# Attention scores of eight-channel heads from two float32r pieces, two heads in the two halves of the tensor engine's rows

## The diff under test

q and k are split into two float32 pieces (the upper 12 significant bits by a bit mask, and the rest) and multiplied as float32r. The 4 products of pieces take 32 rows, the shift one more, so a head fits in 64 rows, and two heads lie in the two halves of the partitions. A step is now a pair of heads, one tile of keys and one half of the queries: still two matmuls of 512 columns, one for each head, each in its own 64 rows. The exponential writes the two halves of its result to two heads. In the stage before, `p0` writes the whole q or k, `rest` masks it and `p2` subtracts; the second casts (`p1`), and the pieces of the shift (`sp0`, `sp1`, `sp2`) are gone. The stored pieces are 2 of float32 where they were 3 of bf16, and a group is loaded in 18 transfers where it was 19. The transposes and sparse products of the side work are cut into halves that stand behind two successive scores; the first of the halves of `turn_out` moves from behind step 8 to behind step 7.

```diff
-PIECES = 3
+PIECES = 2
+HIGH_BITS = -(1 << 12)
+ONE_BITS = 127 << 23
 SHIFT_ROW = PIECES * PIECES * DH
-PACK_ROWS = SHIFT_ROW + PIECES
+PACK_ROWS = SHIFT_ROW + 1
+HALF_ROWS = 64
...
-        self.q_pack = [a.sb("q_pack0", [P, 4, T], BF16)]
-        self.k_pack = [a.sb("k_pack0", [P, 4, T], BF16)]
+        self.q_pack = [a.sb("q_pack0", [P, 2, T])]
+        self.k_pack = [a.sb("k_pack0", [P, 2, T])]
...
+        heads = lambda of: of.rearrange("b (pair two d) t -> two d (b pair) t", two=2, d=DH)
+        at = slice(group * 32, group * 32 + 32)
+        for head in range(2):
+            base = head * HALF_ROWS
+            for i in range(PIECES):
+                for j in range(PIECES):
+                    rows = slice(base + (i * PIECES + j) * DH, base + (i * PIECES + j + 1) * DH)
+                    for pack, of, n in ((q_pack, q, i), (k_pack, k, j)):
+                        sp.dma_start(pack[rows], heads(of[one, n, at])[head]).then_inc(self.packs_loaded[half], 16)
...
-                def left(b, n):
...
-                        dve.scalar_tensor_tensor(
-                            out=rest[:, n], in0=slot_of(*key)[:], scalar=g.bias((B_Q1, B_K1)[n]), in1=pieces[n][:, b % 2, 0], op0=ALU.add, op1=ALU.subtract
-                        ),
...
+                def high(b, n):
+                    dve.wait_ge(whole_ready, nth("p0", b, n))
+                    dve.tensor_scalar(
+                        pieces[n][:, b % 2, 0].bitcast(I32), pieces[n][:, b % 2, 1].bitcast(I32), HIGH_BITS, None, ALU.bitwise_and
+                    ).then_inc(high_ready[n], 1)
+
+                def low(b, n):
+                    dve.wait_ge(high_ready[n], b + 1)
+                    whole = pieces[n][:, b % 2, 1]
+                    dve.tensor_tensor(whole, whole, pieces[n][:, b % 2, 0], ALU.subtract).then_inc(low_ready[n], 1)
...
-                def second(b, n):
-                    wait_kept(act, QK[n], b)
-                    act.activation(pieces[n][:, b % 2, 1], rest[:, n], ACT.Copy).then_inc(second_ready, 1)
...
-PE_AT = (0, 4, 8, 11, 15, 19, 23)
-ACT_AT = (3, 8, 14, 22, 12, 20)
+PE_AT = (0, 4, 7, 8, 11, 12, 15, 16, 19, 20, 23, 24)
+ACT_AT = (3, 8, 14, 22, 13, 21)
...
-                            kt, j = n // 4, n % 4
+                            kt, pair, c = n // 4, n // 2 % 2, n % 2
...
-                            act.activation(probs[:, kt % 2, j, :], scores_ps[n % 2][:], ACT.Exp, scale=SCALE1).then_inc(exp_done, 1)
+                            act.activation(
+                                probs[:, kt % 2, 2 * pair : 2 * pair + 2, c * 512 : c * 512 + 512],
+                                scores_ps[n % 2][:].rearrange("p (h t) -> p h t", h=2),
+                                ACT.Exp,
+                                scale=SCALE1,
+                            ).then_inc(exp_done, 1)
...
-                    for c in range(2):
+                    for head in range(2):
+                        rows = slice(head * HALF_ROWS, head * HALF_ROWS + HALF_ROWS)
                         ins = pe.matmul(
-                            scores_ps[n % 2][:, c * 512 : c * 512 + 512],
-                            k_pack[group % 2][:, j, kt * P : kt * P + P],
-                            q_pack[group % 2][:, j, c * 512 : c * 512 + 512],
+                            scores_ps[n % 2][:, head * 512 : head * 512 + 512],
+                            k_pack[group % 2][rows, pair, kt * P : kt * P + P].bitcast(F32R),
+                            q_pack[group % 2][rows, pair, c * 512 : c * 512 + 512].bitcast(F32R),
                             start=True,
                             stop=True,
                         )
...
-                def turn_weights(b, group, t, number):
-                    free(number)
-                    pe.wait_ge(w_ready, b * GROUPS + group + 1)
-                    for n in range(NT):
+                def turn_weights(b, group, t, number, part):
+                    if part == 0:
+                        free(number)
+                        pe.wait_ge(w_ready, b * GROUPS + group + 1)
+                    for n in halves(part):
                         ins = pe.transpose(misc[:, n * P : n * P + P], e[:, t, n * P : n * P + P], g.ident[:])
-                    ins.then_inc(misc_made, 1)
+                    if part == 1:
+                        ins.then_inc(misc_made, 1)
...
+                            for part in range(2):
+                                side |= {
+                                    PE_AT[2 + part]: lambda part=part: turn_out(*prev, use(*prev, 2), part),
+                                    PE_AT[4 + part]: lambda part=part: turn_weights(*prev, 0, use(*prev, 3), part),
+                                    PE_AT[6 + part]: lambda part=part: sparse_values(*prev, 0, part),
+                                    PE_AT[8 + part]: lambda part=part: turn_weights(*prev, 1, use(*prev, 5), part),
+                                    PE_AT[10 + part]: lambda part=part: sparse_values(*prev, 1, part),
+                                }
```

More of the change, by code:

```diff
@@ L1 @@
-import struct
 from contextlib import ExitStack
@@ L13 @@
 BF16 = mybir.dt.bfloat16
+F32R = mybir.dt.float32r
 I32 = mybir.dt.int32
@@ L1503, in __init__ @@
     def __init__(self, nc):
-        self.q = nc.dram_tensor("q_pieces_dram", [B, PIECES, C, T], BF16, kind="Internal").ap()
-        self.k = nc.dram_tensor("k_pieces_dram", [B, PIECES, C, T], BF16, kind="Internal").ap()
-        self.shift = nc.dram_tensor("shift_pieces_dram", [B, PIECES, HEADS, T], BF16, kind="Internal").ap()
+        self.q = nc.dram_tensor("q_pieces_dram", [B, PIECES, C, T], F32, kind="Internal").ap()
+        self.k = nc.dram_tensor("k_pieces_dram", [B, PIECES, C, T], F32, kind="Internal").ap()
+        self.shift = nc.dram_tensor("shift_dram", [B, HEADS, T], F32, kind="Internal").ap()
         self.h = nc.dram_tensor("h1_dram", [B, NT, P, C], F32, kind="Internal").ap()
@@ L1534, in load_packs, with pads @@
         half = group % 2
[L1535 to L1544, removed]
+        q_pack, k_pack = self.q_pack[half][:].bitcast(I32), self.k_pack[half][:].bitcast(I32)
+        q, k, shift = (of.bitcast(I32) for of in (scratch.q, scratch.k, scratch.shift))
+        heads = lambda of: of.rearrange("b (pair two d) t -> two d (b pair) t", two=2, d=DH)
[7 more added lines that the diff above has]
+                        sp.dma_start(pack[rows], heads(of[one, n, at])[head]).then_inc(self.packs_loaded[half], 16)
+            sp.dma_start(
+                q_pack[base + SHIFT_ROW : base + PACK_ROWS],
+                shift[one, group * 4 : group * 4 + 4].rearrange("b (pair two) t -> two b pair t", two=2)[head],
+            ).then_inc(self.packs_loaded[half], 16)
+    def pads(self, pool, half, ready, done):
+        for c in range(2):
+            rows = slice(c * HALF_ROWS + SHIFT_ROW, c * HALF_ROWS + HALF_ROWS)
+            for i, (pack, value) in enumerate(((self.q_pack, 0), (self.k_pack, ONE_BITS))):
+                pool.memset(pack[half][rows].bitcast(I32), value).then_inc(ready, 1)
+                pool.wait_ge(ready, done + 2 * c + i + 1)
     def load_sparse_q(self, sp, scratch, one, group, t):
@@ L1567 @@
 pick.0 cols center.0 center.1 norm.0 comb.2 pick.1 norm.1 turn.0 pick.2 colk turn.1 stats.2 ht.0 vrow pick.3 ht.1 q.0 rowk sqk.1 p0.0.0 pick.4
[L1568 to L1574, removed]
+square.0.0 sv.1 skk.1 rest.0.0 pick.5 skc.1 k.0 sqd.1 k.1 p0.0.1 p2.0.0 sqout.1 rstd.2 square.0.1 svk.1 qkout.0.0 q.1 p0.1.1 heads rest.0.1 square.1.1
+sv.0 center.2 src.0 nk.0 p0.1.0 p2.0.1 square.1.0 rest.1.1 qkout.0.1 rest.1.0 v.0 svk.0 pick.6 srcout.0 norm.2 p2.1.0 nq.0 p2.1.1 qkout.1.0 pick.7
+kmax.0 qkout.1.1 vk.0 turn.2 bound.0 vout.0 v.1 src.1 root.0 sqk.0 comb.3 ht.2 pads srcout.1 vk.1 q.2 skk.0 vout.1 v.2 p0.2.0 square.2.0 stats.3 k.2
+vk.2 vout.2 p0.2.1 rest.2.0 square.2.1 shift.0 rest.2.1 rstd.3 p2.2.0 src.2 center.3 qkout.2.0 sqd.0 norm.3 srest.0 sqout.0 sv.2 p2.2.1 turn.3 skc.0
+qkout.2.1 sqk.2 ht.3 srcout.2 svk.2 shout.0 k.3 skk.2 skc.2 q.3 p0.3.1 sqd.2 square.3.1 v.3 sqout.2 p0.3.0 rest.3.1 square.3.0 nk.1 vk.3 rest.3.0
+vout.3 first p2.3.1 nq.1 src.3 kmax.1 qkout.3.1 sv.3 bound.1 sqk.3 svk.3 srcout.3 root.1 shift.1 skk.3 p2.3.0 sqd.3 qkout.3.0 srest.1 sqout.3 skc.3
+shout.1
 """
@@ L1593 @@
 QK = ("q", "k")
-THIRDS_ON_POOL = ()
 EARLY = 2
@@ L1695, in combine_and_project @@
         h_t = a.sb("h_t", [P, 2, T])
-        pieces = [a.sb(f"{x}_pieces", [P, 2, PIECES, T], BF16) for x in QK]
-        rest = a.sb("rest", [P, 2, T])
+        pieces = [a.sb(f"{x}_pieces", [P, 2, PIECES, T]) for x in QK]
         square = a.sb("square", [P, 2, 2, T])
@@ L1701, in combine_and_project @@
         shift_rows = a.sb("shift_rows", [P, T])
-        bound, shift_rest = shift_rows[0:NORM_ROWS, :], shift_rows[64 : 64 + NORM_ROWS, :]
-        shift_bf16 = a.sb("shift_pieces", [P, 2, T], BF16)
-        shift_p = [shift_bf16[at : at + NORM_ROWS, i, :] for at, i in ((0, 0), (64, 0), (64, 1))]
```

(119 more changed lines are left out.)

51 lines of the change are left out of this document (8 added, 43 removed).

## The program it belongs to

```python
b, s, d = src.shape                      # 4, 1024, 128
qkv = src @ in_proj_w.T + in_proj_b
q, k, v = jnp.split(qkv, 3, axis=-1)     # each to (b, 16 heads, s, 8)
...
scores = jnp.einsum('bhqd,bhkd->bhqk', q, k) / math.sqrt(dh)
attn = jax.nn.softmax(scores, axis=-1)
ctx = jnp.einsum('bhqk,bhkd->bhqd', attn, v)
...
QK = jnp.einsum('bqr,bkr->bqk', Q, K) / math.sqrt(R)     # R = 64
aw = jax.nn.softmax(QK, axis=-1)
topv, topi = jax.lax.top_k(aw, kk)                       # kk = 204
...
sparse_output = jnp.einsum('bqk,bkd->bqd', sparse_attn, V)
fused = sig * dense_output + (1.0 - sig) * sparse_output
```

## Where the time went without the edit

| | before |
|---|---|
| median of 3 executions | 1460.23 us (1459.78 to 1463.63) |
| the profiled execution, its own time | 1464.92 us |
| span in the profile | 1463.2 us |
| PE busy | 1245.1 us (85%) |
| VectorE busy | 1051.1 us (72%) |
| ScalarE busy | 962.2 us (66%) |
| mean granted TensorE clock | 0.939 |

### Profiler output for the unedited kernel

The page is one execution under the profiler, slowest core; times in us unless marked ns, Lnnn a source line. Parts: engine busy times, 40 slices in busy tenths (PEclk is TensorE's granted clock), DMA queues, the critical chain, the costliest instruction groups (busy, mean ns, idle before and its releaser), DMA issues. The chain is left out here.

```text
span 1463.2 us, 26682 instructions
## 1 busy us (share of the span) xinstructions
PE 1245.1 (85%) x8042; PEld 726.4 (50%) x8121; DVE 1051.1 (72%) x2935; ACT 962.2 (66%) x1419; POOL 410.4 (28%) x458
## 2 busy tenths in 40 slices
PE   6999589999855798999989899898999976989970
PEld 4877489989633132333323233232333335768960
DVE  5655476776685588889888798887898863896232
ACT  4565433333674787888878788887887842877530
POOL 5338776464571100000000000000000000057775
PEclk8999799999887899999999999999999986999995
DMA  9900033233256323212323213322122005012433
GB/s 271 240 1 30 30 92 114 71 90 93 70 181 171 45 39 43 33 31 34 40 45 42 35 24 41 39 43 46 18 34 39 8 4 160 16 55 68 125 99 88
DMA packets 121521, 100.55 MB, mean 69 GB/s; under 512 B 11378, under 2 KB 99920, under 8 KB 121360
## 3 DMA queue, kind: packets, MB, share of 16 engines
q1 hardware_dynamic: 107674, 78.76, 24.3%
q0 software_dynamic: 8192, 16.79, 4.2%
q10 hardware_dynamic: 5542, 3.56, 1.0%
HBM read 56.74 MB, written 42.34 MB: 68 GB/s over the span
## 5 line engine op out<-in xcount | busy, mean ns | idle before, releaser
L2423 ACT ACTIVATE probs<-scores_ps 128x1024 f32<-128x1024 f32 x512 | 506.7, 1026 | 109.6 <-PE scores_ps L2443 107.3
L2443 PE MATMUL scores_ps<-q_pack,k_pack 128*128 128x512 bf16 x946 | 281.2, 386 | 54.5 <-ACT probs L2423 20.9
L2460 PE MATMUL pv_ps<-probs,v_pad 128*32 128x512 f32 x2048 | 274.9, 609 | 1.1 <-ACT probs L2423 1.1
L2615 DVE TENSOR_SCALAR_CACHE_REDUCE junk<-sparse_scores,at 128x1024 f32<-128x1024 f32 x192 | 245.6, 1279 | 6.9
L2443 PEld LDWEIGHTS scores_ps<-q_pack,k_pack 128*128 128x128 bf16 x1024 | 70.4, 98 | 342.9 <-ACT probs L2423 215.0
L2340 POOL COPY v_pad<-v 128x256 f32<-128x256 f32 (+1 forms) x16 | 6.2, 400 | 467.8 <-PE pv_ps L2460 467.6
L1380 ACT ACTIVATE hidden_experts<-pre_experts 128x512 f32<-128x512 f32 x94 | 59.3, 631 | 108.5 <-DVE pre_experts L1314 76.7
L1402 PE MATMUL up_ps_experts<-x_t_experts,up_weights_now_experts 128*128 128x128 f32 x752 | 104.6, 283 | 5.6 <-DVE up_weights_now_experts L1309 4.1
L1402 PEld LDWEIGHTS up_ps_experts<-x_t_experts,up_weights_now_experts 128*128 128x128 f32 x752 | 92.6, 194 | 10.5 <-DVE up_weights_now_experts L1309 7.1
L1409 PE MATMUL down_ps_experts<-weights_t,hidden_experts 128*128 x736 | 97.2, 275 | 0.0
L2460 PEld LDWEIGHTS pv_ps<-probs,v_pad 128*32 128x32 f32 x2048 | 40.5, 108 | 112.1 <-issue 109.7
(11 more groups left out here) (403 smaller groups left out, 2271.2 us busy)
## 6 DMA issues: line engine op xcount, KB each, us to landing
q_pack<-q_pieces_dram SPq DMA_DIRECT2D x135, 64.0 KB
k_pack<-k_pieces_dram SPq DMA_DIRECT2D x135, 64.0 KB
expert_rows_dram<-zeros SPq DMA_DIRECT2D x1, 6400.0 KB, 22.0
x_rows_experts<-expert_rows_dram SPq DMA_DIRECT2D x25, 256.0 KB
expert_rows_dram<-y_rows_experts SPq DMA_DIRECT2D x46, 128.0 KB
q_pieces_dram<-q_pieces_prep SPq DMA_DIRECT2D x12, 256.0 KB, 3.1
k_pieces_dram<-k_pieces_prep SPq DMA_DIRECT2D x12, 256.0 KB, 4.0
expert_rows_dram<-zeros SPq DMA_DIRECT2D x1, 2560.0 KB, 17.3
```

Source lines behind the costliest of these rows:

```text
L2423: act.activation(probs[:, kt % 2, j, :], scores_ps[n % 2][:], ACT.Exp, scale=SCALE1).then_inc(exp_done, 1)
L2443: ins = pe.matmul(scores_ps[n % 2][:, c * 512 : c * 512 + 512], k_pack[group % 2][:, j, kt * P : kt * P + P], q_pack[group % 2][:, j, c * ...
L2460: ins = pe.matmul(pv_ps[32 * j : 32 * j + 32, c, :], v_pad[:, group % 2, kt, j, :], probs[:, kt % 2, j, c * 512 : c * 512 + 512], start=(k ...
L2615: step(dve.tensor_scalar(junk[:], s[:, t, :], at[:, t : t + 1], None, ALU.is_ge, ALU.add, accum_out=count[:, t : t + 1]))
```

## Measured

The kernel needs nearly the same time, 0.41% more.

The changed kernel takes 1464.43 us (median, 1461.34 to 1469.0) where the kernel before takes 1459.05 us (1453.74 to 1463.95) beside it: a ratio of 1.0041, 95% interval 1.0026 to 1.0055. It is 0.4% slower; 1410 us were forecast.

What follows compares the result with a forecast made beforehand. TensorE's order was taken to set the pace in `attend`, with VectorE and ScalarE as floors close below. From 1460 us, 43 us for 16 groups and 7 us for the stage before were taken off: 1410 us, range 1368 to 1446.

Steps and rivals of the forecast that it cites:

- 2.7 us less per group: In `attend`, a group was to fall from 44.4 to 41.7 us, which is 43 us over 16 groups.
- two row halves run side by side: Sparse scores in `attend`: four records needed about 1.06 us, the cost of one product if the halves run together.
- float32r passes as bf16 does: Score matmuls in `attend`: if so, a step saves some 0.2 us, 6.4 us of PE per group.
- strongest way to a slower kernel: Scores in `attend`: float32r passing like float32, a pair 1.06 us instead of 0.49, about 1640 us; slower overall given 0.11.
- The saving of 6.4 us per group: TensorE's score matmuls in `attend`: some 0.2 us saved per step, 6.4 us of PE per group.
- The wait for VectorE: Transpose of the heads' output in `attend`, one step earlier, still waits behind the copy of pv, 1.6 us per group.
- The clock: TensorE's granted clock in `attend`: the forecast gave it no term.
- halved side work stalls ScalarE less: Side work in `attend`: cut in halves, it was to stall ScalarE less; no separate size given.
- The 7 us for the stage ahead: Stage before `attend`: eight casts fewer on ScalarE and some VectorE passes fewer, 7 us saved as much waits on transfers.
- VectorE and ScalarE form a floor close below: In `attend`, VectorE's 38.2 us and ScalarE's 37.5 us per group lie close below PE's 40.8 us.

## Looking back

### Why the prediction was wrong

Main cause of the kernel being slower: with cheaper scores, TensorE's granted clock fell to half behind the pauses in its work, above all behind the wait before the transpose of the heads' output. The attention ran 65 us at half clock, against 21 us before. With redundant score matmuls in the pause ahead of that transpose, which add about 30 us of work, the changed kernel took 1438.5 us instead of 1464.4, and the half-clock time went back to 20 us. The same filling in the kernel before gave 1455.3 us against 1457.9, no difference beyond its interval. So the clock cost the changed kernel some 22 us (1.7% less the 0.2% of the control), and without that loss the change is worth 16 us: 0.9867 against 0.9979 of the time before. Each of the two is known to about 6 us. Between the first and the last copy of pv in the profiles, which leaves out what varies ahead of the attention, the filling won 17.4 us in the changed kernel and 3.6 in the kernel before: 14 us lost to the clock and 8 us won by the change make the 5.5 us by which that stretch is longer. The half-clock time agrees: between the same copies the filling took away 44 us of it in one kernel and 14 in the other, and half of the difference, an estimate of the work lost, is 15 us.

The distance to the forecast has a larger part. 2.7 us less per group were forecast, 40 us over the 15 intervals between these copies. Even between the two filled kernels, which both ran nearly at full clock, a group became only 0.55 us shorter (44.16 to 43.61), 8 us in all. The other 32 us are a saving that was not there or did not reach the time.

Point by point:

- **That two row halves run side by side, and float32r passes as bf16 does, was right.** A further pair costs 0.23 us and not 0.43. The Trainium skill, page "TensorE: Matmul & The Clock Gate", section "Part 3: Packing small matmuls — row/col tiling", says that matmuls in different row groups run concurrently; the trace agrees, with two matmuls of 512 columns in 0.23 us. The forecast's strongest way to a slower kernel, float32r at the price of float32, did not happen.
- **The saving of 6.4 us per group was mis-sized; this is the step behind most of the distance.** It took the saving of 0.2 us, which holds between score pairs in a row, for all 32 steps. Where other work stands behind a pair, it was delayed by 0.43 us where it had been by 0.53, so 0.1 us per step, about 3.5 us per group. By busy time it is less still: with the filling taken off, TensorE was busy an estimated 40.5 us per group in the filled kernel with bf16 scores and 38.6 us in the filled changed kernel, 1.9 us less. Of these, 1.3 us came back as idle time; its waits for ScalarE's exponentials were 26.7 us over the attention against 16.6. Float32r weight loads of 64 rows take 190 ns each where those of bf16 took 98 ns; that this is what hides the rest was not tried.
- **The wait for VectorE was taken as fixed at 1.6 us, and it grew.** It starts when VectorE has the output of the group before and lasts until VectorE has copied it, weighed a sparse tile and read the next sparse scores, 7.3 us in one group (833.8 to 841.1 us). That chain doesn't shorten with TensorE's work: a faster stream only arrives earlier at its end. PE's wait rose from 25.2 to 36.5 us over the attention, 2.4 us per group. With the transpose one step later it was 30.7 us and the kernel 1457.3 us, but then VectorE waited for the transpose. A longer wait does not explain the lost clock by itself: with bf16 scores and the earlier halved transposes it was 31.7 us and 27 us were at half clock; with float32r scores and the transposes whole and at their old steps it was 30.5 us and 52 us were at half clock.
- **The clock was put at nothing; without its 22 us the kernel would have been faster than before.** The forecast knew that TensorE stands still before the transpose and counted that as lost microseconds only. The Trainium skill, same page, section "Part 1: The HAM clock gate", says that the clock is gated down to 1.2 GHz when the array has been idle and released by activity; the trace agrees so far that the granted clock is 1.0 or 0.5 only and falls behind pauses. The pauses were short here, and the fall is not certain: ten waits of 1.9 to 3.6 us were followed by it, five of 2.0 us were not.
- **That halved side work stalls ScalarE less was not borne out.** With the side work whole and at its old steps, the float32r kernel took 1452.3 us, 12 us less than with halves, and was 0.4% faster than the kernel before although it spent 52 us at half clock. So the halves, too, are enough by themselves to turn the sign: with them TensorE was busy 40.5 us per group where it was 39.0, of which an estimated 0.4 us is clock. Alone, in the bf16 kernel, the halves gave 1453.5 us, with a group as long as before (44.3 us). Halves behind two steps end later, and VectorE waits for them: 9.8 us for the sparse products in 400 us, against 3.3 with the side work whole and 0.7 before. Why they cost only together with the float32r scores is open.
- **The 7 us for the stage ahead are not borne out.** In the first pair of profiles the attention began 4.9 us earlier. Over all profiles it began at 474.3 us on average with the old code of that stage (four, 470.9 to 480.2) and at 474.0 us with the new (six, 470.4 to 476.6).
- **That VectorE and ScalarE form a floor close below is neither needed nor excluded.** With every score pair issued twice, the time rose by 72 us, 60% of the work added, so a longer stream of TensorE is on the path. A shorter one wasn't rewarded: with VectorE busy 38 us per group, no kernel had a group under 43.6 us, and no run took work from VectorE or ScalarE.

Open: why the clock stays high with the same early transpose and bf16 scores (0.98). The filling does two things at once, it closes the pause and adds work; the same work at another place in the group was not tried, so it isn't shown which of the two keeps the clock up. With every score pair issued twice the wait before the transpose stayed at 24.8 us and the clock was 0.99.

### What to carry to other kernels

Where TensorE's work is cut in a stage in which other engines keep it waiting, ask first where the idle time will gather, and read the granted clock behind that place: a pause can cost more by the slow work behind it than by its own length. Here a pause of 2.15 us had 6.8 us at half clock behind it, an estimated 3.4 us of work lost. A cheap test is to fill the pause with redundant matmuls into a tile that is being written anyway, with the same filling in the unchanged kernel as the control. And take the saving of a cheaper instruction from its distance to what follows it in the stream, not from its distance to its own kind.

### What the runs showed of the hardware

Two float32r matmuls of 64 rows and 512 columns in the two row halves take 0.23 us together once they follow each other, and 0.43 us until other matmuls begin behind them. A granted clock of 0.5 was seen from 931 to 936 us, right behind a stretch of 4 us in which PE had been busy for 0.66 us, and it held while PE was busy throughout. With float32r scores, 52 us of the attention were at half clock; with bf16 scores and a wait before the transpose at least as long, 27 us. Redundant matmuls in a pause made a kernel 1.7% faster.
